# Three units per head in the first chunks, and rough scores issued behind the scores

## The chip, the cores and the metric

One core of a Trainium2 chip runs the whole program. The metric is device time in microseconds. Five engines work beside each other, each with its own instruction stream that it takes in order, and they meet through semaphores: PE (matrix multiplications, into the eight banks of PSUM), DVE (vector operations), ACT (activations and copies), POOL (element-wise operations on SBUF) and SP (here only DMA).

## The reference

The program is two transformer layers on x of shape (2, 1024, 256); each is x + attention(xn) + feed-forward(xn) with xn = layernorm(x). Layer 0 has a linear attention over memory banks and a gated feed-forward in fp8. Layer 1, which the change is in, has a causal attention with latent keys and values and a feed-forward with a low-rank mixture of experts. The attention in short:

```
q  = xn @ wq                         # 16 heads, 128 + 64 columns
kv = rms_norm((xn @ wkv_a)[..., :64]) # latent, 64 columns
k  = concat(kv @ wkv_b_nope, rope(k_rope));  v = kv @ wkv_b_v
att = softmax(causal(q @ k.T * 192 ** -0.5))
out = (att @ v) @ wo
```

The kernel folds `wkv_b` into the queries and into the output weights, so that every head attends over the same 128 columns (64 latent, 64 rotary) and the 64 latent columns are also the values.

## The kernel before

The 1024 rows of a batch are two chunks of 512 (four tiles of 128 tokens each); chunk n = 0 to 3 is batch b = n // 2 and half c = n % 2. A chunk goes through layer 0, then layer 1; its last part is the attention. In a first chunk (c = 0) the queries see 4 key blocks of 128, in a later one (c = 1) 8. The heads 0 to 15 run one after the other; `step(h, ...)`, written once for each engine, holds one head. Steps 0, 1, 14 and 15 stand alone, the others are in a hardware loop over pairs of heads.

Operands are split in a high and a low bfloat16 part, so a product is three matmuls. A head is done transposed, keys on partitions and queries in the free dimension:

- *Rough scores* (`rough_scores`, L1373 and the mask matmul L1376): for each tile of 128 queries one matmul of the high parts over all keys of a chunk half, into bank 0 or 1. DVE's `row_max` (L983) takes the negated maximum of each row. POOL's `diagonal_max` (L345) spreads the four maxima over a diagonal, `maxd`. In later chunks a row has two halves, which `join_max` (L990) brings together first. All of this is done for head h+1 while head h runs.
- *Scores* (`scores`, L1386 to L1388): for key block j three matmuls into one of four score banks, over the queries of the tiles that see the block: 512 columns, or 384, 256 and 128 at the diagonal. `less_max` adds the mask at the diagonal (L1396) and then the matmul of ones with `maxd` (L1398), which subtracts each query's maximum. For block 0 it waits for `maxd` of this head.
- ACT's `exps` (L559, L560) writes the exponentials twice, in bfloat16 (PH) and in fp32 in place. DVE's `p_low` (L996) subtracts the one from the other (PL). There are four such buffers.
- *Values* (`values`, L1413 to L1416): three matmuls of 64 or 65 columns for each tile, three units behind the scores; they gather the context of 64 columns and the sum of the weights in bank 6 (even heads) or 7 (odd heads).
- The context: ACT's `copy_context` (L568), DVE's `invert` (L1001, one over the sum), POOL's product (L355) into half of `ctok`. For each pair of heads PE's `turn_context` (L1425, four fp32 transposes) writes bank 7, ACT's `context_high` (L572) and DVE's `context_low` (L1007) split it into the places that the queries had. `values` of the next odd head wait for this, as they write bank 7 too.

In PE's stream the order within a head is, for each block j:

```
for j in range(NJ):
    if not last:
        for u in units(j):
            rough_scores(h + 1, u)
    scores(h, j)
    less_max(h, par, j)
    # values three blocks behind; turn_context in one block of every second head
```

`units(0)` is (0, 1), and `units(j)` is (j + 1,) as long as there are rough scores left. So the last rough scores of a head stand in the last block but one. DVE's stream has, for each j, `row_max` of the same units, then `p_low` of block j-1; in a later chunk `join_max` is in the last block but one, and `context_low` in the last block of an even head. In head 0 of a chunk DVE also has `row_stats` of the next chunk (L629 to L638), in head 15 the normalisation of its rows.

Of the kernel before, what the change touches and what calls it, by code (L numbers as in the profile page):

```python
# [34 lines left out]
def fused_two_layers(nc, x_in, const_in, wq0_in, wo0_in, mem_in, mnorm_in, mrow_in, bw_in, bwself_in,  # L35
# [6 lines left out]
    with ctx:  # L42
# [104 lines left out]
        PH = cut.take(RING * CH // 2, bf16).rearrange("p (b n) -> p b n", b=RING)  # L147
        PL = cut.take(RING * CH // 2, bf16).rearrange("p (b n) -> p b n", b=RING)
# [92 lines left out]
        def score_bank(j):  # L241
            return 2 + j % RING
# [55 lines left out]
        def _(pool):  # L298
# [11 lines left out]
            for n in range(B * NC):  # L310
# [22 lines left out]
                def diagonal_max(h, par):  # L333

                    if c:
                        pool.wait_ge(S["nm_ready"], b * H + h + 1)
                        m = nm[:, :]
                    else:
                        pool.wait_ge(S["max_ready"], jn(h, NJ - 1) + 1)
                        m = pm[:, par, 0:TPC]  # L340
                    if not (isinstance(h, int) and h < 2):
                        pool.wait_ge(S["st_ready"], jn(h, 0) - NJ)
                    elif n and isinstance(h, int):
                        pool.wait_ge(S["st_ready"], jn(0, 0))
# [47 lines left out]
        def _(act):  # L392
# [93 lines left out]
            def layer1(n):  # L486
# [65 lines left out]
                def exps(h, j):  # L552

                    w0 = max(0, j - TPC * c) * 128
                    i, p = jn(h, j), j % RING
                    act.wait_ge(S["st_ready"], i + 1)
                    if not (isinstance(h, int) and h == 0 and j < RING):
                        act.wait_ge(S["pv_done"], i - RING + 1)
                    nc.scalar.activation(PH[:, p, w0:CH], ps[:, score_bank(j), w0:CH], ACT.Exp)  # L559
                    nc.scalar.activation(ps[:, score_bank(j), w0:CH], ps[:, score_bank(j), w0:CH], ACT.Exp) \  # L560
                        .then_inc(S["ph_ready"], 1)

                def copy_context(h, par):

                    act.wait_ge(S["pv_done"], jn(h, NJ - 1) + 1)
# [4 lines left out]
                def context_high(pair, bank=7):  # L570
# [3 lines left out]
                                   ps[:, bank, :]).then_inc(S["cth_ready"], 1)  # L574

                def step(h, par, pair=None, first=False):
                    for j in range(NJ):
                        if j == 3 and not first:
                            copy_context(h - 1, 1 - par)
                        if pair is not None and j == (7 if c else 2):  # L580
                            context_high(pair)
                        exps(h, j)
# [3 lines left out]
                with act.Fori(1, H // 2 - 1) as hp:  # L586
                    step(hp * 2, 0, pair=hp - 1 if c else None)
                    step(hp * 2 + 1, 1, pair=None if c else hp - 1)
                step(H - 2, 0, pair=H // 2 - 2 if c else None)
                step(H - 1, 1, pair=None if c else H // 2 - 2)  # L590
                copy_context(H - 1, 1)
                context_high(H // 2 - 1, 3)
# [10 lines left out]
        def _(dve):  # L603
# [247 lines left out]
            def layer1(n):  # L851
# [140 lines left out]
                def p_low(h, j):  # L992
                    w0 = max(0, j - TPC * c) * 128
                    p = j % RING
                    dve.wait_ge(S["ph_ready"], jn(h, j) + 1)
                    v.tensor_tensor(PL[:, p, w0:CH], ps[:, score_bank(j), w0:CH], PH[:, p, w0:CH], ALU.subtract) \  # L996
                        .then_inc(S["pl_ready"], 1)
# [5 lines left out]
                def context_low(pair, bank=7):  # L1003
# [3 lines left out]
                    v.tensor_tensor(at(QTL), ps[:, bank, :], at(QTH), ALU.subtract).then_inc(S["ctl_ready"], 1)  # L1007

                def step(h, par, pair=None, first=False, last=False):

                    for j in range(NJ):
                        if not last:
                            for u in units(j):
                                row_max(h + 1, 1 - par, u)
                        if c and not last and j == NJ - 2:
                            join_max(h + 1, 1 - par)
                        if j >= 1:
                            p_low(h, j - 1)
                        elif not first:
                            p_low(h - 1, NJ - 1)  # L1020
                        if j == 3 and not first:
                            invert(h - 1)
                        if pair is not None and j == (7 if c else 2):
                            context_low(pair)

                        if first and n + 1 < B * NC and j == 0:
                            dve.wait_ge(x_loaded[(n + 1) % NC], ((n + 1) // NC) * 16 + 16)
                            row_stats(n + 1, 0)
                        if last and n + 1 < B * NC and j == ROWS_SLOT[c]:
# [15 lines left out]
                with dve.Fori(1, H // 2 - 1) as hp:  # L1045
                    step(hp * 2, 0, pair=hp - 1 if c else None)
                    step(hp * 2 + 1, 1, pair=None if c else hp - 1)
                step(H - 2, 0, pair=H // 2 - 2 if c else None)
                step(H - 1, 1, pair=None if c else H // 2 - 2, last=True)
                p_low(H - 1, NJ - 1)  # L1050
                invert(H - 1)
                context_low(H // 2 - 1, 3)
# [11 lines left out]
        def _(pe):  # L1064
# [170 lines left out]
            def layer1(n):  # L1235
# [143 lines left out]
                def scores(h, j):  # L1379

                    t0 = max(0, j - TPC * c)
                    if isinstance(h, int) and h == 0 and j < 2:
                        pe.wait_ge(S["qtl_ready"], n * 16 + 15 + j)
                    dst, key = ps[:, score_bank(j), t0 * 128:CH], slice(j * 128, j * 128 + 128)
                    qh, ql = query(QTH, h, t0, TPC), query(QTL, h, t0, TPC)
                    mm(dst, KTH[:, key], qh, start=True, stop=False)  # L1386
                    mm(dst, KTH[:, key], ql, start=False, stop=False)  # L1387
                    mm(dst, KTL[:, key], qh, start=False, stop=False)  # L1388

                def less_max(h, par, j):  # L1390

                    t0 = max(0, j - TPC * c)
                    if j == 0:
                        pe.wait_ge(S["maxd_ready"], n * H + h + 1)
                    if j >= TPC * c:
                        mm(ps[:, score_bank(j), t0 * 128:t0 * 128 + 128], maskb[:, :], identb[:, :],  # L1396
                           start=False, stop=False)
                    mm(ps[:, score_bank(j), t0 * 128:CH], onesb[:, :],  # L1398
                       maxd[:, par, t0:TPC, :].rearrange("p t c -> p (t c)"), start=False, stop=True) \
                        .then_inc(S["st_ready"], 1)  # L1400

                def values(h, par, j, turned=None):

                    if j == 0 and not (isinstance(h, int) and h < 2):
                        pe.wait_ge(S["cv_ready"], n * H + h - 1)
                    if j == 0 and turned is not None:
                        pe.wait_ge(S["ctl_ready"], n * (H // 2) + turned)
                    pe.wait_ge(S["pl_ready"], jn(h, j) + 1)


                    for t in range(max(0, j - TPC * c), TPC):
                        dst, tok = context_bank(par)[:, t, :], slice(t * 128, t * 128 + 128)
                        mm(dst[:, 0:65], PH[:, j % RING, tok], LAT[:, j, 0:65],  # L1413
                           start=j == 0 and t == 0, stop=False)
                        mm(dst[:, 0:64], PH[:, j % RING, tok], LAT[:, j, 65:129], start=False, stop=False)  # L1415
                        last = mm(dst[:, 0:65], PL[:, j % RING, tok], LAT[:, j, 0:65], start=False,  # L1416
                                  stop=j == NJ - 1 and t == TPC - 1)
                    last.then_inc(S["pv_done"], 1)

                def turn_context(pair, bank=7):  # L1420
# [3 lines left out]
                    for t in range(TPC):  # L1424
                        last = nc.tensor.transpose(ps[:, bank, t * 128:t * 128 + 128], ctok[:, t, :], ident)  # L1425
                    last.then_inc(S["ct_ready"], 1)

                def step(h, par, pair=None, turned=None, first=False, last=False):

                    for j in range(NJ):  # L1430
                        if not last:
                            for u in units(j):
# [19 lines left out]
                with pe.Fori(1, H // 2 - 1) as hp:  # L1452
                    step(hp * 2, 0, pair=hp - 1 if c else None)
                    step(hp * 2 + 1, 1, pair=None if c else hp - 1, turned=hp)
                step(H - 2, 0, pair=H // 2 - 2 if c else None)
                step(H - 1, 1, pair=None if c else H // 2 - 2, turned=H // 2 - 1, last=True)
                for j in range(NJ - LAG, NJ):
                    values(H - 1, 1, j)
# [5 lines left out]
                turn_context(H // 2 - 1, 3)  # L1464
# [105 lines left out]
```

## Time and profile before

| | us |
|---|---|
| median of 3 runs | 1103.07 (1102.34 to 1104.3) |
| the profiled execution | 1102.96 |
| its span, first to last instruction | 1101.0 |
| busy: PE | 960.8 (87%) |
| busy: DVE | 826.7 (75%) |
| busy: ACT | 572.3 (52%) |
| busy: POOL | 169.9 (15%) |
| mean granted clock of PE | 0.955 |

A busy time is the union of the engine's instructions. Matmuls are pipelined: one starts before the one ahead has ended, so what a matmul costs PE is the distance of two starts and not its duration. The four attention stretches begin at about 197, 412, 708 and 924 us of the span.

### The profile page before, as it was taken

Reading aid. Unit: us, or ns where it says so; the run is one execution under the profiler, and the core shown is the slowest. Engines: PE = TensorE matmul, PEld = TensorE weight load, DVE = VectorE, ACT = ScalarE, POOL = GpSimd, SP = SyncE. Lnnn points to the kernel's source line nnn. Section 1 sums busy time; section 2 is a strip of 40 time slices with the busy share of each in tenths; the row PEclk is TensorE's granted clock in tenths of the full one; section 3 lists DMA queues with packets and bytes.
Section 4 is the critical chain, followed back from the end, with each engine's and each line's share of the span. In section 5 each row is a group of like instructions: output and inputs, shape, how many; then the busy total and the mean of one; then the engine's idle time right before and its main releaser. Section 6 shows DMA issues by size and latency. Waiting matters only on the chain.

```text
span 1101.0 us, 24387 instructions
## 1 busy us (share of the span) xinstructions
PE 960.8 (87%) x8854; PEld 621.2 (56%) x8974; DVE 826.7 (75%) x1755; ACT 572.3 (52%) x1173; POOL 169.9 (15%) x217
## 2 busy tenths in 40 slices
PE   2858799889878989999999799898897998999998
PEld 1724464666444646666664546466555554666666
DVE  0778749877676599888877676977677679888884
ACT  0343225667432247777774333566551345777774
POOL 0000003332000131111110002332200022111110
PEclk9568899999999999999999899999998999999999
DMA  9700000000001000000000000000000000000000
GB/s 356 231 0 1 1 1 1 1 0 1 1 0 39 1 1 2 1 0 0 0 2 1 30 10 1 1 1 0 1 1 19 1 1 1 2 0 0 0 1 20
DMA packets 12434, 20.14 MB, mean 18 GB/s; under 512 B 1692, under 2 KB 10764, under 8 KB 11860
## 3 DMA queue, kind: packets, MB, share of 16 engines
q1 hardware_dynamic: 6976, 11.94, 3.1%
q10 hardware_dynamic: 5396, 7.35, 1.9%
q8 instruction: 42, 0.69, 0.3%
q14 instruction: 20, 0.16, 0.1%
HBM read 17.19 MB, written 2.10 MB: 18 GB/s over the span
## 4 chain that ended last, share of the span: by engine, by line
PE 62%; DVE 19%; issue 7%; ACT 7%; ACTq 3%; POOL 1%; DVEq 0%; POOLq 0%; another core or an unknown queue 0%
PE ps L1387 6%; PE ps L1118 5%; PE ps L1373 5%; PE ps L1398 5%; PE ps L1119 5%; PE ps L1388 5%; PE ps L1120 5%; PE ps L1386 4%; PE ps L1413 3%; PE ps L1415 3%; PE ps L1416 3%; ACTq L394 2%; DVE arena L948 2%; PE ps L1174 2%; PE ps L1160 2%
## 5 line engine op out<-in xcount | busy, mean ns | idle before, releaser
L559 ACT ACTIVATE arena<-ps 128x512 bf16<-128x512 f32 (+3 forms) x384 | 188.9, 492 | 124.1 <-PE ps L1398 115.7
L983 DVE TENSOR_REDUCE pm<-ps 128x1 f32<-128x512 f32 (+3 forms) x384 | 207.3, 551 | 42.4 <-PE ps L1376 28.2
L996 DVE TENSOR_TENSOR arena<-ps,arena 128x512 bf16<-128x512 f32 (+3 forms) x384 | 208.8, 553 | 25.0 <-ACT ps L560 19.0
L560 ACT ACTIVATE ps<-ps 128x512 f32<-128x512 f32 (+3 forms) x384 | 188.0, 490 | 0.0
L1413 PE MATMUL ps<-LAT,arena 128*128 128x65 bf16 x1152 | 144.2, 193 | 17.8 <-ACT arena L568 6.2
L1415 PE MATMUL ps<-LAT,arena 128*128 128x64 bf16 x1152 | 145.1, 195 | 0.0
L1416 PE MATMUL ps<-LAT,arena 128*128 128x65 bf16 x1152 | 143.3, 192 | 0.0
L1387 PE MATMUL ps<-arena,KTH 128*128 (+4 forms) x384 | 125.6, 327 | 3.2
L1413 PEld LDWEIGHTS ps<-LAT,arena 128*128 128x128 bf16 x1152 | 109.1, 96 | 33.7 <-ACT arena L568 10.9
L1398 PE MATMUL ps<-maxd,onesb 128*128 128x512 bf16 (+3 forms) x382 | 124.8, 327 | 2.6 <-POOL maxd L345 2.6
L1388 PE MATMUL ps<-arena,KTL 128*128 (+4 forms) x384 | 125.6, 327 | 0.0
L1415 PEld LDWEIGHTS ps<-LAT,arena 128*128 128x128 bf16 x1152 | 108.1, 97 | 26.4
L1373 PE MATMUL ps<-KTH,arena 128*128 128x512 bf16 (+3 forms) x356 | 112.3, 322 | 7.3 <-DVE pm L983 4.6
L1416 PEld LDWEIGHTS ps<-LAT,arena 128*128 128x128 bf16 x1152 | 109.0, 99 | 0.0
L1386 PE MATMUL ps<-arena,KTH 128*128 (+4 forms) x322 | 102.0, 317 | 0.7 <-DVE arena L961 0.4
L323 POOL TENSOR_TENSOR arena<-arena,const 128x256 f32<-128x256 f32 x64 | 48.5, 758 | 207.8 <-ACT arena L529 205.6
L529 ACT COPY arena<-ps 128x512 f32<-128x512 f32 x64 | 37.5, 585 | 66.5 <-PE ps L1120 66.5
L355 POOL TENSOR_TENSOR arena<-arena,linv 128x256 f32<-128x256 f32 x64 | 39.2, 613 | 192.7 <-DVE linv L1001 192.7
L1396 PE MATMUL ps<-identb,maskb 128*128 128x128 bf16 x256 | 56.4, 220 | 0.4
L1339 PE MATMUL ps<-const,arena 128*128 128x128 f32 x256 | 41.7, 285 | 16.7 <-DVE arena L955 16.5
L1376 PE MATMUL ps<-maskb,identb 128*128 128x128 bf16 x256 | 55.1, 219 | 0.0
L1398 PEld LDWEIGHTS ps<-maxd,onesb 128*128 128x128 bf16 x384 | 37.5, 98 | 30.1 <-POOL maxd L345 6.2
(225 smaller groups left out, 2059.4 us busy)
## 6 DMA issues: line engine op xcount, KB each, us to landing
arena<-wo_dram ACTq DMA_DIRECT2D x1, 2048.0 KB, 3.9
xg<-x_dram SPq DMA_DIRECT2D x4, 512.0 KB, 8.1
arena<-wqT_dram ACTq DMA_DIRECT2D x1, 2048.0 KB, 15.6
arena<-wg_dram SPq DMA_DIRECT2D x1, 2048.0 KB, 17.9
out_dram<-xg SPq DMA_DIRECT2D x4, 512.0 KB, 2.9
arena<-wgu_dram SPq DMA_DIRECT2D x1, 1376.0 KB
const<-const_dram SPq DMA_DIRECT2D x1, 1216.0 KB, 10.1
arena<-wqr_dram ACTq DMA_DIRECT2D x1, 1024.0 KB, 19.4
```

The source lines that it names most:

```text
L559: nc.scalar.activation(PH[:, p, w0:CH], ps[:, score_bank(j), w0:CH], ACT.Exp)
L560: nc.scalar.activation(ps[:, score_bank(j), w0:CH], ps[:, score_bank(j), w0:CH], ACT.Exp) \
L983: v.tensor_reduce(pm[:, par, j:j + 1], ps[:, bank, 0:w], AX.X, ALU.max, negate=True) \
L996: v.tensor_tensor(PL[:, p, w0:CH], ps[:, score_bank(j), w0:CH], PH[:, p, w0:CH], ALU.subtract) \
L1373: last = mm(ps[:, bank, 0:w], query(QTH, h, t, t + 1), KTH[:, half * 512:half * 512 + w], start=True, stop=half < c)
L1386: mm(dst, KTH[:, key], qh, start=True, stop=False)
L1387: mm(dst, KTH[:, key], ql, start=False, stop=False)
L1388: mm(dst, KTL[:, key], qh, start=False, stop=False)
L1398: mm(ps[:, score_bank(j), t0 * 128:CH], onesb[:, :], maxd[:, par, t0:TPC, :].rearrange("p t c -> p (t c)"), start=False, stop=True) \
L1413: mm(dst[:, 0:65], PH[:, j % RING, tok], LAT[:, j, 0:65], start=j == 0 and t == 0, stop=False)
L1415: mm(dst[:, 0:64], PH[:, j % RING, tok], LAT[:, j, 65:129], start=False, stop=False)
L1416: last = mm(dst[:, 0:65], PL[:, j % RING, tok], LAT[:, j, 0:65], start=False, stop=j == NJ - 1 and t == TPC - 1)
```

## The change

For first chunks the four key blocks of a head become three units: block 0; blocks 1 and 3 side by side in one bank (384 and 128 columns); block 2. Exponentials and low parts are then done for a unit at once. The weight buffers become six, three for each of two heads, and the values of a head are all issued during the next head. Context copy, `invert` and turn move later by as much: the turn of a pair is issued two heads later, into a bank of its own (3). In later chunks the units are the eight blocks as before. There `context_low` moves from the last unit of an even head to the second unit of the following odd head. In both kinds of chunk PE issues `scores` and `less_max` of a unit ahead of the rough scores of the next head. The mask matmul moves into `scores`, ahead of the wait for `maxd`.

```diff
+        UNITS = ((((0, 0, 0),), ((1, 1, 128), (3, 3, 0)), ((2, 2, 256),)),
+                 tuple(((j, max(0, j - TPC), max(0, j - TPC) * 128),) for j in range(2 * TPC)))
+        def score_bank(c, u):
+            return 2 + u % RING if c else (2, 4, 5)[u]
+        def weight_buffer(c, par, u):
+            return u % RING if c else 3 * par + u
+        def turned_bank(c, pair):
+            final = isinstance(pair, int) and pair == H // 2 - 1
+            return (3 if final else 7) if c else (2 if final else 3)
...
+                def scores(h, u):
+                    if isinstance(h, int) and h == 0:
+                        if u < 2:
+                            pe.wait_ge(S["qtl_ready"], n * 16 + 15 + u)
+                    elif not c:
+                        pe.wait_ge(S["pl_ready"], unit_number(b, c, h, u) - NU + 1)
+                    for k, (j, t0, at) in enumerate(UNITS[c][u]):
...
                 def step(h, par, pair=None, turned=None, first=False, last=False):
-                    for j in range(NJ):
+                    for u in range(NU):
+                        scores(h, u)
+                        less_max(h, par, u)
                         if not last:
-                            for u in units(j):
-                                rough_scores(h + 1, u)
-                        scores(h, j)
-                        less_max(h, par, j)
-                        if j >= LAG:
-                            values(h, par, j - LAG, turned)
+                            for j in units(u):
+                                rough_scores(h + 1, j)
+                        if u >= LAG:
+                            values(h, par, u - LAG, turned)
                         elif not first:
-                            values(h - 1, 1 - par, NJ - LAG + j)
-                        if pair is not None and j == (6 if c else 1):
+                            values(h - 1, 1 - par, NU - LAG + u)
+                        if pair is not None and u == (6 if c else 0):
                             turn_context(pair)
```

On ACT `copy_context` of the head before stands behind the last unit in first chunks, and `context_high` in the second unit of an even head. On DVE, in first chunks, `invert(h - 2)` stands in the first unit of head h and `context_low` in the third; in later chunks `context_low` of a pair is in the second unit of the odd head.

```diff
 # DVE
-                        if j == 3 and not first:
+                        if c and u == 3 and not first:
                             invert(h - 1)
-                        if pair is not None and j == (7 if c else 2):
+                        if not c and u == 0 and not (isinstance(h, int) and h < 2):
+                            invert(h - 2)
+                        if pair is not None and u == (1 if c else 2):
                             context_low(pair)
```

## Rows read from the trace of the kernel before

**Rows 1.** Windows of two attention stretches: window, length, busy by engine, PE clock.

```profile
197.00:281.00 84.00, 73.11 (x940) 53.48 (x953) 63.09 (x162) 56.28 (x153) 26.43 (x33) 0.99 0.00 1
412.00:579.00 167.00, 159.94 (x2007) 108.22 (x2038) 143.67 (x300) 125.92 (x281) 27.10 (x34) 1.00 0.00 1
```

**Rows 2.** POOL's timeline, first chunk: start, duration, operation, idle before and releaser.

```profile
234.85 1.04 POOL L345 TENSOR_TENSOR maxd<-identb,pm 128x512 bf16<-128x512 bf16 x1 [2.94 <-PE ps L1398]
...
240.69 1.04 POOL L345 TENSOR_TENSOR maxd<-identb,pm 128x512 bf16<-128x512 bf16 x1 [3.77 <-DVE pm L983]
...
245.24 1.04 POOL L345 TENSOR_TENSOR maxd<-identb,pm 128x512 bf16<-128x512 bf16 x1 [2.94 <-PE ps L1398]
```

**Rows 3.** PE's timeline in an even head of the first chunk, block by block.

```profile
235.85 0.19 PE L1413 MATMUL ps<-LAT,arena 128*128 128x65 bf16 x1 [1.03 <-ACT arena L568]
...
237.62 0.38 PE L1398 MATMUL ps<-maxd,onesb 128*128 128x512 bf16 x1
...
239.22 0.38 PE L1373 MATMUL ps<-KTH,arena 128*128 128x512 bf16 x1
...
239.44 0.22 PE L1376 MATMUL ps<-maskb,identb 128*128 128x128 bf16 x1
...
239.49 0.27 PE L1386 MATMUL ps<-arena,KTH 128*128 x1
...
239.99 0.19 PE L1413 MATMUL ps<-LAT,arena 128*128 128x65 bf16 x1
...
240.08 0.22 PE L1386 MATMUL ps<-arena,KTH 128*128 x1
...
240.36 0.19 PE L1413 MATMUL ps<-LAT,arena 128*128 128x65 bf16 x1
...
240.72 0.22 PE L1373 MATMUL ps<-KTH,arena 128*128 128x128 bf16 x1
...
241.00 0.10 PEld L1387 LDWEIGHTS ps<-arena,KTH 128*128 128x128 bf16 x1
```

**Rows 4.** The same head: DVE's last row maximum and PE's wait for POOL.

```profile
239.85 0.68 DVE L983 TENSOR_REDUCE pm<-ps 128x1 f32<-128x512 f32 x1
...
241.78 0.10 PEld L1396 LDWEIGHTS ps<-identb,maskb 128*128 128x128 bf16 x1 [0.47 <-POOL maxd L345]
```

**Rows 5.** PE's timeline: the first subtraction of head 0 and of head 15, first chunk.

```profile
197.44 0.63 PE L1398 MATMUL ps<-maxd,onesb 128*128 128x512 bf16 x1
...
272.42 0.38 PE L1398 MATMUL ps<-maxd,onesb 128*128 128x512 bf16 x1
```

**Rows 6.** Timeline of the later chunk around two changes of head.

```profile
482.08 1.04 POOL L345 TENSOR_TENSOR maxd<-identb,nm 128x512 bf16<-128x512 bf16 x1 [3.00 <-DVE nm L990]
...
483.43 0.69 DVE L1007 TENSOR_TENSOR arena<-ps,arena 128x512 f32 x1 [0.69 <-ACT arena L572]
...
483.77 0.38 PE L1398 MATMUL ps<-maxd,onesb 128*128 128x512 bf16 x1
...
484.24 0.19 PE L1416 MATMUL ps<-LAT,arena 128*128 128x65 bf16 x1
...
484.86 0.39 PE L1373 MATMUL ps<-KTH,arena 128*128 128x512 bf16 x1 [0.43 <-DVE pm L983]
...
493.02 1.04 POOL L345 TENSOR_TENSOR maxd<-identb,nm 128x512 bf16<-128x512 bf16 x1 [3.00 <-DVE nm L990]
...
494.24 0.38 PE L1398 MATMUL ps<-maxd,onesb 128*128 128x512 bf16 x1
```

**Rows 7.** DVE's timeline in head 0 of the first chunk: row statistics.

```profile
197.41 1.39 DVE L629 BATCH_NORM_STATS2 stats<-xg 128x6 f32<-128x256 f32 x4
...
199.40 0.55 DVE L983 TENSOR_REDUCE pm<-ps 128x1 f32<-128x384 f32 x1
```

**Rows 8.** Windows of layer 0's end in the next chunk, columns as in rows 1.

```profile
619.00:625.80 6.80, 2.36 (x20) 1.87 (x20) 4.50 (x15) 1.07 (x2) 0.89 (x2) 1.00 0.00 1
625.80:633.00 7.20, 5.47 (x25) 4.96 (x25) 3.56 (x7) 1.01 (x1) 0.61 (x1) 0.53 0.35 109
```

More of the change, by code:

```diff
@@ L568, in copy_context, with context_high @@
                     nc.scalar.copy(cv[:, :, 0:65], context_bank(par)[:, :, 0:65]).then_inc(S["cv_ready"], 1)
-                def context_high(pair, bank=7):
+                def context_high(pair):
                     act.wait_ge(S["ct_ready"], n * (H // 2) + pair + 1)
@@ L1001, in invert, with context_low @@
                     v.reciprocal(linv[:, :], cv[:, :, 64]).then_inc(S["linv_ready"], 1)
-                def context_low(pair, bank=7):
+                def context_low(pair):
                     dve.wait_ge(S["cth_ready"], n * (H // 2) + pair + 1)
@@ L1044, in layer1 @@
                 step(1, 1)
[L1045 to L1050, printed above, removed]
+                if not c:
+                    step(2, 0)
+                    step(3, 1)
+                with dve.Fori(1 if c else 2, H // 2 - 1) as hp:
+                    step(hp * 2, 0, pair=None if c else hp - 2)
+                    step(hp * 2 + 1, 1, pair=hp - 1 if c else None)
+                step(H - 2, 0, pair=None if c else H // 2 - 3)
+                step(H - 1, 1, pair=H // 2 - 2 if c else None, last=True)
+                p_low(H - 1, 1, NU - 1)
+                if not c:
+                    invert(H - 2)
+                    context_low(H // 2 - 2)
                 invert(H - 1)
-                context_low(H // 2 - 1, 3)
+                context_low(H // 2 - 1)
             layer0(0, None)
@@ L1377, in rough_scores @@
                     last.then_inc(S["rough_ready"], 1)
[L1379 to L1388, printed above, removed]
@@ new lines, in less_max @@
+                def less_max(h, par, u):
+                    if u == 0:
+                        pe.wait_ge(S["maxd_ready"], n * H + h + 1)
+                    for k, (j, t0, at) in enumerate(UNITS[c][u]):
+                        last = mm(ps[:, score_bank(c, u), at:at + (TPC - t0) * 128], onesb[:, :],
+                                  maxd[:, par, t0:TPC, :].rearrange("p t c -> p (t c)"), start=False,
+                                  stop=k == len(UNITS[c][u]) - 1)
+                    last.then_inc(S["st_ready"], 1)
@@ L1418, in values, with turn_context @@
                     last.then_inc(S["pv_done"], 1)
-                def turn_context(pair, bank=7):
+                def turn_context(pair):
                     pe.wait_ge(S["ctok_ready"], n * H + pair * 2 + 2)
@@ L1451, in layer1 @@
                 step(1, 1)
[L1452 to L1458, printed above, removed]
+                if not c:
+                    step(2, 0)
+                    step(3, 1)
+                with pe.Fori(1 if c else 2, H // 2 - 1) as hp:
+                    step(hp * 2, 0, pair=hp - 1 if c else hp - 2)
+                    step(hp * 2 + 1, 1, turned=hp)
+                step(H - 2, 0, pair=H // 2 - 2 if c else H // 2 - 3)
+                step(H - 1, 1, turned=H // 2 - 1, last=True)
+                if not c:
+                    turn_context(H // 2 - 2)
+                for u in range(NU - LAG, NU):
+                    values(H - 1, 1, u)
                 if n + 1 < B * NC:
```

137 lines of the change are left out of this document (74 added, 63 removed).

## The prediction

> **What bounds the kernel now.** I read the windows of the four attention stretches first, then the timelines of POOL, PE and DVE inside one of each kind. The windows say where room is: in a first chunk (c = 0) PE is busy for 73.11 of 84 us, in a later one (c = 1) for 159.94 of 167 [rows 1]. So a later chunk is bound by PE's own work and a first chunk nearly is; DVE and ACT have room in both. The change takes no matmul from PE, so all it can win is PE's idle time, and all it can lose is new idle time on PE.
>
> Where is that idle time? POOL builds `maxd` once per head, so the distance of two such instructions is the time of a head. In a first chunk two heads take 245.24 - 234.85 = 10.39 us [rows 2]. The PE timeline shows the larger part of the idle: at 235.85 the values of an odd head's first block stand 1.03 us idle [rows 3], put down to an ACT copy; in the code those values wait for the context turn, which uses bank 7, their own. The other part is small: PE's weight load for the first masked subtraction of the next head waits 0.47 us for `maxd` [rows 4]. In a later chunk the one gap of a pair is at the odd head's rough score of tile 1: PE starts it at 484.86, 0.62 us after a 65-column matmul that itself needs 0.03, because DVE's low-part subtraction of the context (483.43) held up the row maximum that frees bank 0 [rows 6]. That is 0.59 us in some 20.8.
>
> **The loop that the change lengthens.** `maxd` of head h+1 needs the maximum of its last rough score, and PE, which takes its matmuls in order, cannot pass `less_max` of head h+1 without it. So a head takes at least: PE from `less_max(h,0)` to the last rough score of h+1, then the chain DVE, POOL, PE. Now: `less_max` of an even head starts at 237.62, the mask matmul that closes the rough score of tile 3 at 239.44: 1.82 us [rows 3]. The chain: the mask's 0.22 and a hand-over of 0.04 to DVE, 0.68 row maximum, 0.16 until POOL starts (239.85 + 0.68 to 240.69), 1.04 for `maxd`, 0.06 to PE [rows 2 to 4]: 2.20. DVE was 0.15 late here (239.85 instead of 239.70), and 1.82 + 2.20 + 0.15 is the 4.2 us of that head. PE's work in such a head is hardly less, so the loop just fits.
>
> **First chunks, step by step.** With three units the last rough score goes out in the last unit, and behind that unit's scores and subtraction. What moves ahead of it, all from [rows 3]: scores and subtraction of block 2 (239.49 to 239.99) 0.50; those of block 3 (240.08 to 240.36) 0.28; the rough scores of tiles 0 and 1 (240.72 to 241.00) 0.28; and 24 value matmuls of the previous head where there were 15, at 0.03 each (12 in 240.36 to 240.72), 0.27. Together 1.33. The loop becomes 1.82 + 1.33 + 2.20 = 5.35 us, and 5.82 in a step with a context turn, whose four transposes cost PE 0.47 (below). Behind the last rough score PE has only 0.05 mask, 0.18 values and 0.70 scores left, 0.93 against a chain of 2.20: a stall of 1.27 in every head.
>
> What goes: the 1.03 us wait for the turn. Its bank is now 3, two heads stand between a head and its turn, and the loop is longer than every link of that path; the loop takes its place as what is late. A pair is then 5.35 + 5.82 = 11.17 against 10.39.
>
> From head 0 to head 15 there are 15 distances and 6 turns. In the first, DVE also computes row statistics, 199.40 - 197.41 = 1.99 us [rows 7], which now start behind rough scores that follow `less_max`; no values are there (-0.72): 5.35 - 0.72 + 1.99 = 6.62. Bounds: 4.63, if DVE hides them, and 6.62; I take the high end, as the row maximum of tile 2 stands right behind them. Sum: 6.62 + 14 x 5.35 + 6 x 0.47 = 84.3. Now it is 272.42 - 197.44 = 75.0 [rows 5]. So +9.3 in each of two first chunks, **+18.7**. Bounds of the chain: 2.16 (no hand-over) to 2.35 (DVE as late as now), -1 to +4 over 30 heads.
>
> What I price at nothing: one 512-column pair of exponentials and one low-part subtraction in place of a 384 and a 128 (ACT and DVE, 0.05 to 0.2 us less a head, both idle beside the stall; if the stall went, they would still lie beside PE); the copy of the context at the end of a head, `invert` a head later, and POOL's product behind them (they end some 2 us into a 5.35 us head); the new wait of `scores` for the subtraction a head earlier (done over 1 us before; were it late, the scores and all of PE behind them would be); and on DVE the low parts, which now stand behind row maxima that come later: the values that need them come a whole head later in first chunks and two units later in the others. The end of a chunk keeps its chain of copy, `invert`, product, turn: 0, between -0.5 and +0.5.
>
> **Later chunks.** The same move takes cover from the loop. In a head with a turn `maxd` ends at 482.08 + 1.04 = 483.12 and `less_max` starts at 483.77, 0.65 later; in the next, without a turn, 494.24 - 494.06 = 0.18 [rows 6]. The difference is the turn, 0.47. Of each 0.06 is hand-over, so the slack is 0.59 and 0.12. The change moves ahead of the last rough score the scores and subtraction of a 256-column block, 0.50, and moves behind `less_max` the rough scores of tile 0, 0.22 (512 columns, 239.22 to 239.44) and 0.11 (a 128 and its mask, by columns of the 0.28 that a 128, a 256 and two masks take) [rows 3]: 0.83 less cover. New stalls: 0.71 without a turn, 0.24 with one. The later `context_low` removes 0.59 in six odd heads. Eight distances without and seven with a turn: 8 x 0.71 + 7 x 0.24 - 6 x 0.59 = 3.8. The last distance loses 0.33 more, since today it has no rough scores for a next head. Unknown is how late DVE is at the last row maximum, which now comes in a shorter interval behind the one before: 0 to 0.2 a head, I take 0.07, 1.1 in all. The row statistics delay the first distance of the one later chunk that has them by 0 to 1.99; I take 1.2. So 6.4 and 5.2, say **+11**.
>
> **The sum.** 18.7 + 11 = 29.7. The profiled execution took 1102.96 us, 1.96 around its span of 1101.0, and 0.11 below the median of 1103.07. Less half a microsecond for the tails: **1132 us**.
>
> **Rivals.** (a) *The cover holds and the removed waits come back as gain.* Then a first-chunk pair is PE's work alone, twice 5.35 - 1.27 = 4.08 and a turn of 0.47, 8.63, which saves 1.76 in six pairs of two chunks, 21, and the later chunks save 7: 1075 us. For it: both waits named above are real. Against it: it decides at 0.93 us of PE work against a chain of 2.20, which the order of the code fixes. 4%. (b) *First chunks lose, later ones don't*: DVE is on time and the 0.59 is joined by other small gains; 1102.96 + 18.7 - 1 = 1121. It decides at a slack of 0.83 in heads that have 0.12. 12%. (c) *The removed turn balances the loop in first chunks* (the chain or the values are shorter than I read, by 0.4 us a head), later ones lose 11: 1114. 5%. (d) *The clock falls.* Before, a first chunk has PE idle for 13% of the time at a granted 0.99 [rows 1], while a stretch with PE busy for 2.36 of 6.80 us still ran at 1.00 and was followed by one at 0.53 [rows 8]; in the changed kernel PE is idle for some 23% of a first chunk, in gaps of 1.3 us, between the two. Each microsecond of the 3.15 on PE costs one more at 1.2 GHz; were half of a first chunk so, 15 heads of 3.15: 47 us, 1179. 5%. The Trainium skill, "TensorE: Matmul & The Clock Gate", section "A second HAM failure mode: psum-queue depth-cycling", has this case: frequent short idles between groups of matmuls made the clock swing between its two levels. By that rule the time is (d)'s; rows 1 show a kernel with such idles at full clock, so the trace so far does not bear it out here.
>
> **How the numbers follow.** My forecast holds 74%, (a) 4, (b) 12, (c) 5, (d) 5. Bounds: the chain -1 to +4, DVE in later chunks -2 to +4, statistics -5 to 0, tails 1 either way. The range 1119 to 1142 takes these and (b) in, and leaves out (a), (c), (d). A measurement tells 0.2%, about 2.2 us, from no change. Faster: (a), 4%. Within: a (c) with a smaller loss in later chunks, 3%. Slower: 93%.
>
> **What would show it.** Right: POOL's `maxd` in first chunks every 5.35 and 5.82 us; PE's first subtraction of a head waiting for POOL about 1.2 us in 30 heads there, 0.2 to 0.8 in later chunks; no wait of the values for an ACT copy; a first chunk some 9 us longer, a later one 5 or 6; PE's granted clock as before. Wrong: `maxd` done before PE asks for it, a first-chunk pair under 10.4 us, or a later chunk no longer than before.

## The result, and the profile after

The changed kernel takes 1133.37 us (median; 1132.86 to 1133.82) against 1103.68 us for the kernel before, run beside it (1102.34 to 1108.12). The ratio is 1.026, 95% interval 1.024 to 1.029: slower by 2.6%. The forecast was 1132.

First the windows of the four attention stretches of the changed kernel, in order; the columns are those of rows 1.

```profile
197.00:291.00 94.00, 75.42 (x958) 55.04 (x957) 62.40 (x147) 55.46 (x121) 26.81 (x33) 0.99 0.00 1
420.00:593.00 173.00, 165.08 (x2041) 108.31 (x2041) 141.68 (x301) 126.19 (x281) 26.82 (x34) 0.99 0.00 1
723.00:818.00 95.00, 76.27 (x959) 54.53 (x958) 62.87 (x147) 55.46 (x121) 26.82 (x33) 1.00 0.00 1
947.00:1120.00 173.00, 167.33 (x2056) 109.89 (x2057) 138.94 (x287) 125.60 (x280) 25.52 (x32) 0.98 0.00 1
```

Against [rows 1] a first chunk is some 10 us longer and a later one 6 or more, with ACT and DVE as busy as before or less. PE's busy time rises too, by 2.3 us in the first stretch and 5.1 in the second, although it was given no work: the new profile holds 18 and 34 matmul records more there, and a part of the second stretch ran at half clock (below). So these columns do not tell where the time went; PE's waits do. They stand on the page, in the groups of the values and of the subtraction, first before the change (L1413, L1398) and then after it (L1454, L1436); behind the bar are busy time, mean of one, idle time before it, and what ended it.

```profile
L1413 PE MATMUL ps<-LAT,arena 128*128 128x65 bf16 x1152 | 144.2, 193 | 17.8 <-ACT arena L568 6.2
L1398 PE MATMUL ps<-maxd,onesb 128*128 128x512 bf16 (+3 forms) x382 | 124.8, 327 | 2.6 <-POOL maxd L345 2.6
...
L1436 PE MATMUL ps<-maxd,onesb 128*128 128x512 bf16 (+3 forms) x384 | 122.2, 332 | 41.1 <-POOL maxd L361 39.4
L1454 PE MATMUL ps<-LAT,arena 128*128 128x65 bf16 x1152 | 141.3, 193 | 1.9 <-DVE arena L1022 1.9
L1436 PEld LDWEIGHTS ps<-maxd,onesb 128*128 128x128 bf16 x384 | 36.4, 98 | 85.9 <-POOL maxd L361 67.0
```

The subtraction waits 39.4 us for `maxd`, where the group had 2.6 before, and its weight load, which PE can take ahead of its matmul, 67.0, against 14.8 in the two groups of before (8.6 ahead of the mask, L1396, and 6.2 ahead of the subtraction, L1398); the values wait 1.9 us, where they had 17.8. So the wait for the context turn went, and a larger one came for `maxd`. The chain that ended last now has POOL's `maxd` as its first entry, with 6% of the span; before, it was not among the first fifteen.

```profile
POOL maxd L361 6%; PE ps L1152 5%; PE ps L1436 5%; DVE pm L1008 5%; PE ps L1154 5%; PE ps L1153 5%; PE ps L1407 4%; DVE arena L1022 4%; PE ps L1425 3%; PE ps L1427 3%; PE ps L1426 3%; ACTq L410 2%; DVE arena L973 2%; PE ps L1208 2%; PE ps L1454 1%
```

One head of a first chunk, in the timeline of POOL and PE (start, duration, operation, idle before and releaser):

```profile
235.17 1.04 POOL L361 TENSOR_TENSOR maxd<-identb,pm 128x512 bf16<-128x512 bf16 x1 [2.49 <-DVE pm L1008]
...
239.67 0.69 DVE L1008 TENSOR_REDUCE pm<-ps 128x1 f32<-128x512 f32 x1
...
240.53 1.04 POOL L361 TENSOR_TENSOR maxd<-identb,pm 128x512 bf16<-128x512 bf16 x1 [1.99 <-DVE pm L1008]
...
241.62 0.39 PE L1436 MATMUL ps<-maxd,onesb 128*128 128x512 bf16 x1 [0.91 <-POOL maxd L361]
...
246.39 1.04 POOL L361 TENSOR_TENSOR maxd<-identb,pm 128x512 bf16<-128x512 bf16 x1 [2.43 <-DVE pm L1008]
```

The last row maximum ends at 240.36, `maxd` runs from 240.53 to 241.57, PE goes on at 241.62 and had nothing to do just before. It is the same everywhere: in all four chunks, each of the 15 heads behind the first starts its subtraction 0.05 to 0.06 us after its `maxd` ends, where in the kernel before the distance was 0.12 to 1.74. From 235.17 a head without a turn takes 5.36 us, from 240.53 one with a turn 5.86: 11.22 a pair, against 10.39 in [rows 2]. In a later chunk:

```profile
483.63 1.04 POOL L361 TENSOR_TENSOR maxd<-identb,nm 128x512 bf16<-128x512 bf16 x1 [2.64 <-DVE nm L1015]
...
494.28 1.04 POOL L361 TENSOR_TENSOR maxd<-identb,nm 128x512 bf16<-128x512 bf16 x1 [2.99 <-PE ps L1436]
...
504.93 1.04 POOL L361 TENSOR_TENSOR maxd<-identb,nm 128x512 bf16<-128x512 bf16 x1 [2.64 <-DVE nm L1015]
```

A head takes 10.65 us, with or without a turn; in [rows 6] PE was the bound and the turn made the difference.

The table has the time from the first subtraction of head 0 to that of head 15 in each chunk, from the starts in the traces, for all profiled executions; the runs below are named in the next section.

| kernel | chunk 0 (first) | 1 (later) | 2 (first) | 3 (later) | median us |
|---|---|---|---|---|---|
| before | 75.0 | 154.2 | 75.3 | 153.3 | 1103.7 |
| changed | 84.5 | 160.4 | 85.6 | 161.4 | 1133.4 |
| ahead_all | 71.8 | 150.4 | 72.4 | 150.6 | 1088.4 |
| ahead_first | 71.9 | 159.8 | 72.0 | 160.4 | 1107.4 |
| behind_only | 84.8 | 159.9 | 84.7 | 158.8 | 1132.9 |
| maxd_twice | 104.5 | 178.5 | 103.4 | 178.2 | 1209.6 |
| one_earlier | 76.6 | 157.2 | 76.7 | 157.2 | 1109.8 |
| low_later | 75.5 | 152.6 | 75.3 | 152.6 | 1100.3 |
| ahead_earlier | 67.0 | 150.4 | 67.1 | 150.4 | 1077.9 |

The first four columns of the changed kernel are together 34.1 us above those of before, the span 31.0: what lies between the stretches became 3 us shorter.

### The profile page after: what moved, and what is told of

Read it like the earlier page. It is cut to its first block, busy times and chain, and to the rows that moved or that the text cites. A ratio compares the mean times of both kernels' runs of the same rounds, so it can differ in the third digit from the quotient of the medians.

```text
span 1132.0 us, 24400 instructions
## 1 busy us (share of the span) xinstructions
PE 977.0 (86%) x8974; PEld 621.7 (55%) x8974; DVE 817.2 (72%) x1723; ACT 569.3 (50%) x1109; POOL 170.8 (15%) x217
## 4 chain that ended last, share of the span: by engine, by line
PE 51%; DVE 26%; issue 9%; POOL 6%; ACT 5%; ACTq 2%; POOLq 0%; DVEq 0%
POOL maxd L361 6%; PE ps L1152 5%; PE ps L1436 5%; DVE pm L1008 5%; PE ps L1154 5%; PE ps L1153 5%; PE ps L1407 4%; DVE arena L1022 4%; PE ps L1425 3%; PE ps L1427 3%; PE ps L1426 3%; ACTq L410 2%; DVE arena L973 2%; PE ps L1208 2%; PE ps L1454 1%
## 5 line engine op out<-in xcount | busy, mean ns | idle before, releaser
L578 ACT ACTIVATE arena<-ps 128x512 bf16<-128x512 f32 (+1 forms) x352 | 183.3, 521 | 156.2 <-PE ps L1436 155.1
L1022 DVE TENSOR_TENSOR arena<-ps,arena 128x512 bf16<-128x512 f32 (+1 forms) x352 | 203.2, 585 | 7.9 <-ACT ps L579 7.6
L579 ACT ACTIVATE ps<-ps 128x512 f32<-128x512 f32 (+1 forms) x352 | 181.8, 517 | 0.0
L1436 PE MATMUL ps<-maxd,onesb 128*128 128x512 bf16 (+3 forms) x384 | 122.2, 332 | 41.1 <-POOL maxd L361 39.4
L1454 PE MATMUL ps<-LAT,arena 128*128 128x65 bf16 x1152 | 141.3, 193 | 1.9 <-DVE arena L1022 1.9
L1455 PE MATMUL ps<-LAT,arena 128*128 128x64 bf16 x1152 | 142.0, 195 | 0.0
L1456 PE MATMUL ps<-LAT,arena 128*128 128x65 bf16 x1152 | 140.3, 191 | 0.0
L1425 PE MATMUL ps<-arena,KTH 128*128 (+4 forms) x384 | 126.3, 329 | 4.7 <-DVE arena L1022 3.1
L1426 PE MATMUL ps<-arena,KTH 128*128 (+4 forms) x384 | 126.2, 329 | 0.0
L1454 PEld LDWEIGHTS ps<-LAT,arena 128*128 128x128 bf16 x1152 | 108.7, 96 | 25.2 <-DVE arena L1022 2.5
L1407 PE MATMUL ps<-KTH,arena 128*128 128x512 bf16 (+3 forms) x384 | 119.6, 330 | 0.0
L1436 PEld LDWEIGHTS ps<-maxd,onesb 128*128 128x128 bf16 x384 | 36.4, 98 | 85.9 <-POOL maxd L361 67.0
L545 ACT COPY arena<-ps 128x512 f32<-128x512 f32 x64 | 37.5, 586 | 66.5 <-PE ps L1154 66.5
```

What stands on the lines that cost most here:

```text
L578: nc.scalar.activation(PH[:, p, cols], s, ACT.Exp)
L579: nc.scalar.activation(s, s, ACT.Exp).then_inc(S["ph_ready"], 1)
L1022: v.tensor_tensor(PL[:, p, cols], ps[:, score_bank(c, u), cols], PH[:, p, cols], ALU.subtract) \
L1407: last = mm(ps[:, bank, 0:w], query(QTH, h, t, t + 1), KTH[:, half * 512:half * 512 + w], start=True, stop=half < c)
L1425: mm(dst, KTH[:, key], qh, start=k == 0, stop=False)
L1436: last = mm(ps[:, score_bank(c, u), at:at + (TPC - t0) * 128], onesb[:, :], maxd[:, par, t0:TPC, :].rearrange("p t c -> p (t c)"), start=F ...
```

## The experiments

The theory under test is the *loop*: a head lasts from its first subtraction, over PE's work up to the last rough score of the next head, through DVE's maximum and POOL's `maxd`, to the next first subtraction. Its rivals are the *units* (the wide unit, its buffers and waits, and the late context cost the time), the *order itself* (scores ahead of rough scores put ACT's and DVE's work at worse times, wherever the last rough score is), and PE's *clock*.

**ahead_all: the old order, the rest of the change kept.**

```diff
                     for u in range(NU):
+                        if not last:
+                            for j in units(u):
+                                rough_scores(h + 1, j)
                         scores(h, u)
                         less_max(h, par, u)
-                        if not last:
-                            for j in units(u):
-                                rough_scores(h + 1, j)
```

> The changed kernel with the rough scores issued ahead of scores and subtraction again, in both kinds of chunk; three units, six buffers and both later context steps stay. Loop theory (a head lasts from its first subtraction to the next through the last rough score, row maximum and maxd): in first chunks PE has 0.22 + 0.36 + 0.22 + 0.77 + 0.22 + 0.36 + 0.22 = 2.37 us ahead of the chain of 2.20, so maxd comes every 4.57 us and 5.04 with a turn, and heads 0 to 15 take about 72 us (before 75.0, changed 84.5). In later chunks no stall for maxd and no 0.59 us gap: about 150.5 us (before 154.2, changed 160.4). Total about 1090. Rival, the units: if wide second units, the new wait for the low part or the late context cost the time, first chunks stay at 80 us or more and the total above 1110.

Measured: 1088.38 us, 0.984 of the kernel before (0.981 to 0.987). POOL's timeline in a first chunk:

```profile
229.97 1.04 POOL L361 TENSOR_TENSOR maxd<-identb,pm 128x512 bf16<-128x512 bf16 x1 [2.04 <-DVE pm L1008]
...
234.57 1.04 POOL L361 TENSOR_TENSOR maxd<-identb,pm 128x512 bf16<-128x512 bf16 x1 [1.93 <-DVE pm L1008]
...
239.62 1.04 POOL L361 TENSOR_TENSOR maxd<-identb,pm 128x512 bf16<-128x512 bf16 x1 [2.04 <-DVE pm L1008]
```

4.60 and 5.05 us a head, where the loop gave 4.57 and 5.04; in later chunks 9.87 and 10.34, PE's own work. The order alone is worth 45 us of the changed kernel, and the units with the late context gain 16 us over the kernel before, which took 1104.57 beside this run. As a cause of the loss the units are out.

**ahead_first: the old order in first chunks alone.**

```diff
+                        if not last and not c:
+                            for j in units(u):
+                                rough_scores(h + 1, j)
                         scores(h, u)
                         less_max(h, par, u)
-                        if not last:
+                        if not last and c:
```

> As the run before it, but in first chunks alone; later chunks keep the rough scores behind the scores. Loop theory: the two kinds of chunk are apart, so first chunks as there (4.57 and 5.04 us a head, about 12.5 us less in each than the changed kernel) and later ones as in the changed kernel (10.65 us a head): about 1108. Rival, the units: as the changed kernel, 1125 or more. Rival, that later chunks lose nothing by the order: the same time as the run before it.

Measured: 1107.42 us (1.0024 of before, 1.0009 to 1.0039). First chunks are those of ahead_all, later ones 10.63 to 10.65 us a head as in the changed kernel. So the 45 us divide into 26 for the order in first chunks and 19 for the order in later ones, and each kind of chunk keeps its time when the other is changed.

**behind_only: the kernel before with the new order, nothing else.**

```diff
+                        scores(h, j)
+                        less_max(h, par, j)
                         if not last:
                             for u in units(j):
                                 rough_scores(h + 1, u)
-                        scores(h, j)
-                        less_max(h, par, j)
```

> The kernel before with one edit: scores and subtraction of a block ahead of the rough scores. Loop theory: in first chunks PE has 2.60 us instead of 1.82 ahead of the chain, so an even head takes 4.80 (before 4.23) and an odd one, which waits for the turn, at least its 6.16: 11 us a pair, 79.5 us for heads 0 to 15. Later chunks 10.65 a head as in the changed kernel, 160 us. Total about 1125, two thirds of the loss or more. Rival, the units: the order costs nothing, 1103.

Measured: 1132.87 us, 1.025 of before (1.021 to 1.028). The order alone, put into the kernel before, makes it as slow as the whole change. That the two times are equal is a coincidence: here the order costs 28 us, while in the changed kernel it costs 45 and hides the 16 that the other parts gain. POOL's timeline in a first chunk:

```profile
234.14 1.04 POOL L345 TENSOR_TENSOR maxd<-identb,pm 128x512 bf16<-128x512 bf16 x1 [4.17 <-DVE pm L983]
...
239.46 1.04 POOL L345 TENSOR_TENSOR maxd<-identb,pm 128x512 bf16<-128x512 bf16 x1 [3.71 <-DVE pm L983]
...
245.54 1.04 POOL L345 TENSOR_TENSOR maxd<-identb,pm 128x512 bf16<-128x512 bf16 x1 [4.00 <-DVE pm L983]
```

A pair takes 11.40 us, by first subtractions 4.97 and 6.4 to 6.6. The expectation of 1125 was too low: it kept the odd head at its 6.16 and gave the even one 4.80. The wait of the odd head's values stayed, and the odd heads grew too, by some 0.3 us. The timelines show the link that moved: the last row maximum, the low part of the context (`context_low`), and the values that wait for it, first in the kernel before and then here.

```profile
234.00 0.69 DVE L983 TENSOR_REDUCE pm<-ps 128x1 f32<-128x512 f32 x1 [0.24 <-PE ps L1376]
235.07 0.68 DVE L1007 TENSOR_TENSOR arena<-ps,arena 128x512 f32 x1
...
238.61 0.69 DVE L983 TENSOR_REDUCE pm<-ps 128x1 f32<-128x512 f32 x1 [0.26 <-PE ps L1376]
239.68 0.68 DVE L1007 TENSOR_TENSOR arena<-ps,arena 128x512 f32 x1
240.46 0.19 PE L1413 MATMUL ps<-LAT,arena 128*128 128x65 bf16 x1 [1.52 <-issue]
```

The odd heads shown start their subtraction at 231.46 and 235.30. From there the row maximum starts after 2.54 us before and after 3.31 here, the low part stands behind it in DVE's order, and the values start after 4.39 and 5.16, 0.77 us later. From the values to the next subtraction it is 0.50 us less, as the rough scores of tiles 0 and 1 now come behind that; this leaves the 0.27 by which the head grew, 6.16 to 6.43.

**maxd_twice: POOL's step done twice in the changed kernel.** The second repeats the first and gives the same values.

```diff
+                    nc.gpsimd.tensor_tensor(maxd[:, par], identb[:, :].unsqueeze(1).broadcast_to([128, TPC, 128]),
+                                            m.unsqueeze(2).broadcast_to([128, TPC, 128]), ALU.mult) \
+                        .then_inc(S["maxd_half"], 1)
+                    pool.wait_ge(S["maxd_half"], n * H + h + 1)
                     nc.gpsimd.tensor_tensor(maxd[:, par], identb[:, :].unsqueeze(1).broadcast_to([128, TPC, 128]),
```

> The changed kernel with POOL's spreading of the maxima done twice, the second after the first, so that the chain is 1.04 us and a hand-over longer; nothing else. Loop theory: every head of both kinds takes 1.05 to 1.15 us more (first chunks 6.45 and 6.95, later ones 11.75), 60 heads: 63 to 69 us, total about 1199. Rival, that PE's work or its clock sets the head: less than half of that, under 1166.

Measured: 1209.59 us, 76 more than the changed kernel. In the steady heads each kind gained 1.11 us: 6.47 and 7.0 in the first chunk, 11.76 in later ones. That is 67 us for 60 heads, as the loop has it. Of the other 9, 6 lie inside the four stretches, over half of them in the first; windows of that one, columns as in rows 1:

```profile
199.00:206.00 7.00, 3.75 (x41) 2.36 (x39) 4.70 (x17) 2.42 (x6) 3.44 (x4) 0.99 0.00 1
206.00:209.40 3.40, 3.40 (x32) 2.42 (x29) 1.49 (x4) 1.69 (x4) 0.00 (x0) 0.50 0.00 0
209.40:219.70 10.30, 6.04 (x75) 4.08 (x74) 4.99 (x11) 4.09 (x10) 4.77 (x5) 1.00 0.01 2
219.70:223.10 3.40, 3.40 (x28) 2.40 (x28) 1.13 (x4) 1.09 (x2) 0.61 (x1) 0.50 0.00 0
223.10:240.00 16.90, 11.93 (x153) 8.57 (x151) 9.93 (x21) 8.88 (x20) 6.41 (x7) 1.00 0.01 2
240.00:300.00 60.00, 42.30 (x542) 30.96 (x542) 33.17 (x76) 31.06 (x68) 23.41 (x28) 1.00 0.00 0
```

In this kernel PE's clock does fall within a chunk, twice, behind stretches in which PE was busy for 3.75 of 7.00 and 6.04 of 10.30 us; its two heads there take 8.0 and 8.1 us. Through the rest, at 42.30 of 60.00, it stays at 1.00. The clock rival has a place here, but not in the changed kernel's steady heads.

**one_earlier: the new order kept, the last rough scores one unit earlier.**

```diff
-                    return (0, 1) if j == 0 else (j + 1,) if j + 1 < NJ else ()
+                    return ((0, 1), (2, 3))[j] if j < 2 else (j + 2,) if j + 2 < NJ else ()
...
-                        if c and not last and u == NU - 2:
+                        if c and not last and u == NU - 3:
                             join_max(h + 1, 1 - par)
```

> The changed kernel, its order kept (rough scores behind scores and subtraction), but the rough scores from tile 1's end on issued one unit earlier in both kinds of chunk: units 0, 1 get two each. Loop theory: what costs is where the last rough score stands, not that it follows the scores. First chunks: 0.22 + 0.28 + 0.36 + 0.77 + 0.22 + 0.22 + 0.22 = 2.29 us ahead of the chain of 2.20, 4.5 us a head and 5.0 with a turn; later chunks get over a microsecond of cover back and run at PE's own 9.87 and 10.34. Total 1088 to 1093. Rival, the order itself (ACT's and DVE's work of a unit comes at a worse time): 1110 or more.

Measured: 1109.83 us, 1.006 of before (1.004 to 1.008). This is 24 us better than the changed kernel, but some 19 short of what the loop gave and at the bound of the rival, the order itself (1110 or more): the expectation failed. PE no longer waits for `maxd` in steady heads (it is ready 0.2 us early in first chunks, 0.7 in later ones), yet a head takes 4.87 and 5.32 us, in later chunks 10.34 and 10.5. The timeline shows what took its place, first in a first chunk, then in an odd head of a later one:

```profile
226.05 0.68 DVE L1008 TENSOR_REDUCE pm<-ps 128x1 f32<-128x512 f32 x1
...
226.64 1.28 DVE L1022 TENSOR_TENSOR arena<-ps,arena 128x512 bf16<-128x512 f32 x2
...
227.47 0.39 PE L1425 MATMUL ps<-arena,KTH 128*128 x1 [0.62 <-DVE arena L1022]
...
475.56 0.20 PE L1454 MATMUL ps<-LAT,arena 128*128 128x65 bf16 x1 [0.30 <-DVE arena L1022]
```

DVE takes its instructions in order, so the low part of block 0 (the first of the two L1022) stands behind two row maxima, and the new wait of the scores, for the low part that frees their bank, is then the late one. In the later chunk the values wait for a low part. With the old order (ahead_earlier, below) the same two row maxima stand ahead of the same low part, but come sooner, and PE's scores do not wait. So the order has a second cost, which in the changed kernel lies behind the wait for `maxd`. The first heads of the later chunks, partly at half clock, add to the miss: 11.75 us each, 9.33 and 9.52 in ahead_all. The loop theory is right on what binds the changed kernel; that the place of the last rough score is the order's only cost is refuted.

**low_later: the kernel before with the later low part of the context, in later chunks alone.**

```diff
-                        if pair is not None and j == (7 if c else 2):
+                        if pair is not None and j == (1 if c else 2):
                             context_low(pair)
...
-                    step(hp * 2, 0, pair=hp - 1 if c else None)
-                    step(hp * 2 + 1, 1, pair=None if c else hp - 1)
+                    step(hp * 2, 0)
+                    step(hp * 2 + 1, 1, pair=hp - 1)
```

> The kernel before with one edit: in later chunks the low part of the turned context two units later. Loop theory: the 0.59 and 0.47 us gaps of odd heads at the rough score of tile 1 go, odd heads take 9.87 us and nothing comes in their place, as 0.12 us of slack at maxd stays: 6 x 0.59 + 7 x 0.47 = 6.8 us less, about 1097. Rival, a new wait (the subtraction meets another row maximum, or the values wait for it): 1102 to 1106.

Measured: 1100.27 us, 0.996 of before (0.995 to 0.998). The gap is gone: the rough score of [rows 6] now follows its forerunner by 0.03 us,

```profile
484.83 0.19 PE L1416 MATMUL ps<-LAT,arena 128*128 128x65 bf16 x1
484.86 0.38 PE L1373 MATMUL ps<-KTH,arena 128*128 128x512 bf16 x1
```

and the odd heads take 9.87 us. Behind their first heads the two later chunks are 3.8 and 2.8 us shorter, together nearly what was expected, yet the total gained only about half of it. In the profiled execution the first head of each later chunk takes 11.5 us instead of 9.33, at half clock, which takes back 4.4. The ten times lie between 1096.4 and 1102.27, and the profiled execution is the longest; whether the others had such first heads, the times alone don't tell.

**ahead_earlier: the old order, and in first chunks the last two rough scores together.** To ahead_all this adds, for PE and DVE:

```diff
                 def units(j):
+                    if not c:
+                        return ((0, 1), (2, 3), ())[j]
                     return (0, 1) if j == 0 else (j + 1,) if j + 1 < NJ else ()
```

> The run with the rough scores ahead everywhere, and in first chunks the last two rough scores together in the second unit. Loop theory: in first chunks PE has 0.22 + 0.36 + 0.22 + 0.22 = 1.02 us ahead of the chain, whose end then lies before PE's own work is done: a head takes PE's 4.08 us, 4.55 with a turn, heads 0 to 15 some 65 us (71.8 with the order alone), and the total is 1088 less 13, about 1075. Rival, that DVE, with two row maxima ahead of the low part, becomes the bound: 4.3 to 4.6 us a head, 1083 to 1090.

Measured: 1077.91 us, 0.977 of before (0.976 to 0.979), the fastest of all. POOL's timeline in a first chunk:

```profile
229.86 1.04 POOL L361 TENSOR_TENSOR maxd<-identb,pm 128x512 bf16<-128x512 bf16 x1 [0.51 <-PE ps L1440]
...
234.46 1.04 POOL L361 TENSOR_TENSOR maxd<-identb,pm 128x512 bf16<-128x512 bf16 x1 [0.88 <-PE ps L1440]
...
239.03 1.04 POOL L361 TENSOR_TENSOR maxd<-identb,pm 128x512 bf16<-128x512 bf16 x1 [0.51 <-PE ps L1440]
```

These lines put POOL's wait down to PE, but that is the later of two semaphores and not the one that held it: the buffer's last reader is a subtraction two heads back, long done, and POOL starts 0.17 us after DVE's last row maximum (the pair below ends at 229.69), the hand-over that the prediction's chain has. POOL is still released by DVE; what changed is that `maxd` is now ready 0.7 us before PE wants it.

```profile
228.05 0.33 PE L1411 MATMUL ps<-KTH,arena 128*128 128x384 bf16 x1 [0.25 <-DVE pm L1010]
...
228.57 1.12 DVE L1010 TENSOR_REDUCE pm<-ps 128x1 f32<-128x384 f32 x2
```

Heads take 4.55 with a turn and 4.62 without; PE's own work is 4.55 and 4.08, which the first heads of the chunk, ahead of the hardware loop over pairs, reach. The 0.5 us left in a head without a turn is a gap of 0.4 and one of 0.1 at the last two rough scores of the next even head (tiles 2 and 3): each waits for the row maximum that frees its bank, and DVE comes to that late, behind the low part of the context (227.03 to 227.71). So the rival, DVE as the bound, holds in these heads alone. This is most of why the total is 3 us above the 1075 expected.

## Why the prediction came out as it did

*The loop of a first chunk* was the step that carried the sum, and it held: 5.35 and 5.82 us predicted, 5.36 and 5.87 to 5.93 measured in chunk 0. Head 0 with the row statistics took 6.46 and 6.34, near the 6.62 that the high end gave; the last row maximum stood behind the statistics there, as said, and `maxd` came behind it. Heads 0 to 15 take 84.5 where 84.3 was predicted. In chunk 2 they take 85.6, since its heads of the loop over pairs took 5.50 and 6.0; PE's starts there show an extra 0.08 us between the first two rough scores, which explains part of the 0.13. *The wait of the values went*, and the stall for `maxd` came: 1.27 us predicted. The trace has 1.09 us, with a gap of 0.18 at the change of heads in front of it that the stall covers.

*Later chunks*: 9.87 + 0.71 + 0.07 without a turn and 10.34 + 0.24 + 0.07 with one are both 10.65, and 10.65 is what they take. Over chunk 1 they take 6.2 us more, against 6.4. Half a microsecond of this agreement is luck: head 0 of chunk 1 began at half clock (granted 0.50 and 0.71 from 420.07 to 424.07) and took 11.54 us, where it takes 11.07 at full clock in ahead_first and behind_only. In chunk 3 the step failed: 8.1 us more where 5.2 was predicted. Of the 2.9 us, 2.5 are head 0, with 12.53 us where 9.33 + 0.71 was said; towards the rest goes the gap that the later `context_low` removes, put at 0.59 us in six heads, which was only 0.47 in this chunk of the kernel before.

```profile
947.00:950.00 3.00, 2.87 (x9) 1.22 (x10) 0.89 (x2) 1.09 (x2) 0.08 (x1) 0.50 0.00 0
950.00:953.00 3.00, 3.00 (x12) 1.21 (x11) 1.76 (x4) 1.83 (x4) 0.00 (x0) 0.62 0.00 0
953.00:956.00 3.00, 3.00 (x40) 1.97 (x39) 2.73 (x5) 2.52 (x5) 0.00 (x0) 1.00 0.00 0
```

The windows of that head show PE at 0.50 and 0.62 of its clock (1.2 GHz for most of it); in behind_only, whose chunk 3 starts at full clock, the same head takes 10.00. So "the granted clock as before" held for the steady heads and failed for the first head of the later chunks; the prediction had no term for it. Such stretches stand at the start of one or more of the chunks 1 to 3 in every other profiled execution, ahead_all and ahead_earlier among them, but not in the one of before. One execution of each kernel does not tell whether the order makes them likelier, and this stays open.

*The tails* were put at -0.5 us; between the stretches the changed kernel is 3.1 us shorter: 0.8 ahead of chunk 0, 1.0 behind it, 2.3 behind chunk 2, and 1.0 longer behind chunk 1. This step missed by more than its bound of 1. The other runs narrow it down. Behind the first chunks the stretch to the next chunk's attention is shorter in every kernel with the three units but maxd_twice: 138.96 to 139.54 us behind chunk 0, against 139.93 to 139.97 in before, behind_only and low_later, and 138.66 to 139.41 behind chunk 2, against 140.93 to 142.02. So most of that gain goes with the units and the late context, not with the order; which step of a chunk's end brings it was not separated. The 0.8 ahead of chunk 0 and the 1.0 behind chunk 1 go with the clock: PE is at 1.2 GHz for 66.5 us of the first before and 63.5 after, and for 6.8 and 12.9 us of the second. The two misses, +2.9 in chunk 3 and -2.6 between the chunks, nearly cancel. First chunks were 1.1 us longer than the +18.7 said, and +11 was rounded down from 11.6. That 1132 comes within 2 us of the measured time is therefore partly luck.

*Priced at nothing*: the wide unit's work and the late context were hidden, as said, and ahead_all shows that they gain as soon as the stall is gone. The wait of the scores for the low part ("done over 1 us before") was hidden too, but only by the stall. In head 0 of the first chunks it was not done before: behind the row statistics PE waits 1.46 and 1.63 us for it, and only because `maxd` comes later still does this cost nothing.

```profile
201.36 0.39 PE L1425 MATMUL ps<-arena,KTH 128*128 128x512 bf16 x1 [1.46 <-DVE arena L1022]
```

one_earlier shows its price without that cover, 0.6 us a head in first chunks. The prediction named who would stand behind it and not that it was the next in line.

*The rivals.* (a), 1075 us, needs the chain covered: with the old order and two rough scores moved ahead that state exists, at 1078. (b) and (c) fell with the 10.65 and 5.36 us heads. (d) did not come in the steady heads: PE is idle for 20% of the first stretch above, at a granted 0.99. The Trainium skill's rule that short idles between groups of matmuls make the clock swing ("TensorE: Matmul & The Clock Gate", "A second HAM failure mode: psum-queue depth-cycling") is not borne out by these heads; the first heads of maxd_twice, with stalls of 2.1 to 2.3 us, agree with it.

## What to carry to other kernels

In a loop where one engine's queue is paced by a result that leaves for other engines and comes back, find the last instruction that feeds that result and count the work queued between it and the wait: moving work from behind it to ahead of it costs twice, in a longer way there and in less cover. Feed the round trip first, then do the work that hides it; here the same restructuring lost 2.6% with the feed last and gained 2.3% with it moved up. And where a long stall goes, the waits that it covered come to light one by one, so each needs a price of its own.

## What the runs showed of the hardware

PE at half clock at the start of an attention stretch had no place in the prediction, though the execution of before has it in chunk 0 (granted 0.56 from 197.44 to 199.44). With the new order, the first head of chunk 3 takes 10.00 us at full clock (behind_only) and 12.53 when it starts at half clock (the changed kernel). In maxd_twice the clock fell after stretches in which PE was busy for 3.75 of 7.00 us and 6.04 of 10.30, with no single gap between matmuls over 2.3 us, and stayed at 2.4 GHz over 60 us in which PE was busy for 42.30 and stalled about as long in every head.
